# Stores of expanded unit rows issued by ScalarE instead of SP

### What does this kernel compute?

```python
def _gcn_conv(x, W, b, src, dst, norm, n_nodes):      # layer 2, called twice
    h = x @ W
    msg = h[src] * norm[:, None]
    agg = jax.ops.segment_sum(msg, dst, num_segments=n_nodes)
    return agg + b

# layer 4
msgs = feat[src_idx] * affine[:, None]
agg = jax.ops.segment_sum(msgs, dst_idx, num_segments=feat.shape[0])
out = jnp.concatenate([feat, agg], axis=-1) @ mlp_w.T + mlp_b
```

### Which lines change?

ACT itself issues the store of a slot, right behind the emptying and behind a wait for its own count of emptied banks. SP only issues the loads of bytes. Slots, banks, counts and all other waits are as before.

```diff
-            def store_units(p, i, r):
-                sp.wait_ge(e_ev, i * FR + (listed(p) + r + 5))
-                sp.nop(nofuse=True)
-                sp.dma_start(units_dram[ds(i * (FR * UNITS) + r * UNITS, UNITS), 0:UNIT * F], UR[:, r % 4, :]).then_inc(s_ur[r % 4], 16)
-
             def expand_io(p):
                 for b in range(3):
                     load_src(p, b, b)
                 with sp.Fori(0, SROUNDS - 1) as i:
                     for b in range(4):
                         load_src(p, i * 4 + (b + 3), (b + 3) % 4)
-                        for r in range(4 * b, 4 * b + 4):
-                            store_units(p, i, r)
-                for b in range(4):
-                    if b == 0:
-                        load_src(p, SROUNDS * 4 - 1, 3)
-                    for r in range(4 * b, 4 * b + 4):
-                        store_units(p, SROUNDS - 1, r)
+                load_src(p, SROUNDS * 4 - 1, 3)
...
                         act.wait_ge(e_mm, i * FR + (listed(p) + r + 5))
                         act.wait_ge(s_ur[r % 4], i * 64 + 16 * (SGROUPS // 4 * (p - 2) + r // 4 + 1))
                         act_fn(UR[:, r % 4, :], PS[2 + r % 4][:, 0:UNIT * F], ACT.Copy).then_inc(e_ev, 1)
+                        act.wait_ge(e_ev, i * FR + (listed(p) + r + 5))
+                        act.dma_start(units_dram[ds(i * (FR * UNITS) + r * UNITS, UNITS), 0:UNIT * F], UR[:, r % 4, :]).then_inc(s_ur[r % 4], 16)
```

### What did one profiled run look like?

One profiled execution on the slowest core, in us unless ns is written; L12 is line 12 of the kernel. 1 busy time (PEld: TensorE's weight loads), 2 busy tenths in 40 slices (PEclk: granted clock), 3 DMA queues, 4 the chain that ended last, 5 costly groups with the idle time before them and its releaser, 6 DMA issues.

```text
span 9564.5 us, 215672 instructions
## 1 busy us (share of the span) xinstructions
PE 7558.0 (79%) x45189; PEld 6293.9 (66%) x45190; DVE 5735.8 (60%) x18774; ACT 3500.4 (37%) x11044; POOL 4966.0 (52%) x5138
## 2 busy tenths in 40 slices
PE   3788888887466777767699698888898886898887
PEld 2555555555255555555599688776788775888777
DVE  5777777776744444444488645665445666545666
ACT  4555555554122222222211443000343000447994
POOL 2777777776077777777700002775001775004773
PEclk6555555555755555555599899997799998999997
DMA  3555555545022222222277587556487556786554
GB/s 104 148 151 152 153 150 152 153 135 73 21 66 66 65 66 65 66 65 66 62 232 230 173 257 227 157 156 99 145 258 230 157 158 106 222 258 202 157 157 78
DMA packets 916778, 1347.54 MB, mean 141 GB/s; under 512 B 236099, under 2 KB 728861, under 8 KB 916607
## 3 DMA queue, kind: packets, MB, share of 16 engines
q1 hardware_dynamic: 592816, 754.91, 26.2%
q0 software_dynamic: 238880, 579.40, 24.4%
q10 hardware_dynamic: 85040, 12.78, 0.7%
HBM read 810.68 MB, written 535.77 MB: 141 GB/s over the span
## 4 chain that ended last, share of the span: by engine, by line
DMA 29%; issue 24%; POOL 16%; PE 15%; DVE 8%; ACT 3%; DVEq 3%; SPq 1%; POOLq 1%; ACTq 0%
DMA units_dram<-G 13%; PE banks L882 10%; POOL rows_dram L629 10%; DMA BIG<-units_dram,idx_u 8%; DMA G<-table,idx_st 6%; POOL G L568 4%; POOL BIG L577 3%; ACT G L1138 2%; DVE AGG L1322 2%; DVE Z L1345 1%; DVEq L1306 1%; PE banks L899 1%; DMA rows_dram<-H,idx_st 1%; DVE CT L1634 1%; DVE prod L1354 1%
## 5 line engine op out<-in xcount | busy, mean ns | idle before, releaser
L577 POOL DMA_INDIRECT BIG<-units_dram,idx_u x1632 | 1611.8, 988 | 2768.2 <-issue 2619.8
L629 POOL DMA_INDIRECT rows_dram<-H,idx_st x1664 | 1629.3, 979 | 514.6 <-issue 488.9
L568 POOL DMA_INDIRECT G<-table,idx_st x1664 | 1595.6, 959 | 547.4 <-issue 383.7
L882 PE MATMUL banks<-BIG,CT 128*128 128x96 f32 x8704 | 1211.8, 287 | 172.9 <-DVE CT L1634 94.3
L882 PE MATMUL banks<-BIG,S 128*128 128x96 f32 x8704 | 1201.8, 286 | 171.9 <-DVE S L1634 95.5
L882 PEld LDWEIGHTS banks<-BIG,CT 128*128 128x128 f32 x8704 | 1078.3, 197 | 293.0 <-DVE CT L1634 228.0
L882 PEld LDWEIGHTS banks<-BIG,S 128*128 128x128 f32 x8704 | 1076.4, 197 | 281.3 <-DVE S L1634 211.5
L1138 ACT ACTIVATE G<-banks 128x384 f32<-128x384 f32 x1632 | 798.6, 490 | 879.7 <-DMA units_dram<-G 737.5
L707 PE MATMUL banks<-WE,CT 32*128 32x192 f32 x3328 | 791.7, 597 | 392.5 <-DVE Z L1345 368.8
L1634 DVE TENSOR_TENSOR CT<-iota_row,BIG 128x512 f32<-128x512 f32 x1088 | 751.5, 691 | 478.2 <-DMA BIG<-units_dram,idx_u 401.2
L1634 DVE TENSOR_TENSOR S<-iota_row,BIG 128x512 f32<-128x512 f32 x1088 | 750.9, 690 | 377.4 <-DMA BIG<-units_dram,idx_u 342.3
(11 more groups left out here) (287 smaller groups left out, 11633.7 us busy)
## 6 DMA issues: line engine op xcount, KB each, us to landing
units_dram<-G SPq DMA_DIRECT2D x1632, 192.0 KB, 3.2
rows_dram<-blank SPq DMA_DIRECT2D x182, 600.0 KB
BIG<-rows_dram SPq DMA_DIRECT2D x272, 400.0 KB, 3.7
Z<-src_dram SPq DMA_DIRECT2D x306, 256.0 KB, 4.1
BIG<-dst_dram SPq DMA_DIRECT2D x416, 128.0 KB, 3.1
CT<-in_eaT SPq DMA_DIRECT2D x1664, 16.0 KB
G<-table,idx_st POOLq DMA_INDIRECT x1664
rows_dram<-H,idx_st POOLq DMA_INDIRECT x1664, 2.4
```

What stands on the lines that cost most here:

```text
L568: return pool.indirect_dma_start(out=G[:, u, 0:width], out_offset=None, in_=src_table, in_offset=bass.IndirectOffsetOnAxis(ap=idx_st[:, u: ...
L577: pool.indirect_dma_start(out=RD[:, r % DR_SLOTS, :], out_offset=None, in_=units_dram, in_offset=bass.IndirectOffsetOnAxis(ap=idx_u[:, par ...
L629: pool.indirect_dma_start(out=rows_dram, out_offset=bass.IndirectOffsetOnAxis(ap=idx_st[:, u:u + 1], axis=0), in_=MSG[:, u, :], in_offset= ...
L882: last = mm(PS[r % 4][:, 0:F], HOT[r % 4][:, u, :], rows[u], start=(u == 0), stop=(u == UNIT - 1))
```

### What were the times without the change?

| | before |
|---|---|
| median of three runs | 9562.35 us (9559.39 to 9572.4) |
| the profiled execution | 9566.28 us |
| its span | 9564.5 us |
| PE busy | 7558.0 us (79%) |
| DVE busy | 5735.8 us (60%) |
| ACT busy | 3500.4 us (37%) |
| POOL busy | 4966.0 us (52%) |
| emptying of the banks (line 1138), 1632 times | 798.6 us |
| idle of ACT before it, until a store landed | 737.5 us |

### Did it help?

The kernel now needs 3.2% more time.

The changed kernel takes 9868.9 us (9856.88 to 9892.15, four runs) and the kernel before 9567.38 us (9559.39 to 9574.21, four runs): a ratio of 1.0318, interval 1.0297 to 1.034, or 301.5 us more.

What follows compares the result with a forecast made beforehand. It took the round of four slots, emptying and landing, as today's bound. With ScalarE's chain, 544 groups at 1.27 us make 691 us a pass, some 130 us more, 390 us over three passes: 9940 us, range 9770 to 10130 us.

Steps and rivals of the forecast that it cites:

- What bounds the kernel before: Three expansion passes: the round of four slots, emptying and landing, bounds, about 4.1 us for four groups, TensorE close behind.
- The floor of a pass: Expansion passes: TensorE's busy 517.66 us of 567 us is the least a pass can take.
- way to a faster kernel: Passes: issue overlaps the next activation or costs some 0.3 us, group under 1.0 us, kernel 9440 us; chance of faster 0.08.
- The hand-over from ScalarE to SP taken away: Round of the slots: SP's start about 0.2 us after the emptying goes; alone, at most 45 us gained each pass.
- The chain on ScalarE: ScalarE in the passes: emptying, wait and issue in line, 1.27 us a group, 5.1 us for four against 4.1 us.
- The wait: ScalarE between emptying and issue: 0.16 us, and two waits on counts instead of one address raise 1.24 to 1.27 us.
- TensorE's clock: Passes: clock, 0.99 of full speed, falls as TensorE idles a quarter of the time, more than forecast; no chance given.

### Why the prediction held, and which terms were off

**Main cause.** After the change ScalarE issues each store itself, and a group costs ScalarE 0.49 us for the emptying, 0.17 us until its own count lets the issue start, 0.34 us for the issue and 0.17 us to the next start: 1.17 us one behind the other, against 1.02 us a group in the kernel before. The passes grew by 290.3 us, and the kernel by 301.5 us. That the order of the instructions does it, and neither the queue nor the slots, is shown by two kernels with eight slots instead of four and all stores issued by ScalarE: with the store right behind its own emptying 9842.2 us, with the store one group later 9378.29 us. Nor did TensorE hold it up: in the changed kernel a bank's products were done 2.93 us before its emptying began.

**What bounds the kernel before: right.** The prediction named the round of four slots, emptying and landing. With eight slots, SP still issuing and two more waits ahead of the passes, the kernel fell to 0.9808 of its time (0.9792 to 0.9825).

**The floor of a pass: wrong in size.** The prediction took TensorE's busy 517.66 us for it, and so a gain of at most 45 us a pass. With eight slots and SP issuing a pass ran in 486.4 us, 0.896 us a group. Each unbroken stretch of products reads longer than the time by which it holds up the next one: two groups read as 2.02 or 1.95 us with four slots and with eight, but without a pause the next two start 1.79 to 1.86 us after them. With a pause that excess counts as busy time. In the changed kernel, with a pause at nearly each group, the same products read as 589 us. The prediction's way to a faster kernel, 9440 us, was undersized by this; it did not come about.

**The hand-over from ScalarE to SP taken away: right in direction, and small.** The prediction read 0.2 us between the end of the first emptying and SP's issue, and at most 45 us a pass to gain if only this counted. With SP 0.22 us stood there and with ScalarE itself 0.17 us, so only 0.05 us went. The store also landed sooner, 2.7 instead of 3.2 us, with 218 instead of 252 GB/s under way. With ScalarE's order as the bound, neither helped; no run measured the shorter hand-over by itself.

**The chain on ScalarE: right; its terms were 0.1 us too large.** The prediction added up emptying, wait and issue to the next start, 0.49 + 0.16 + 0.59, and took 1.27 us a group. The emptying and the wait came out at 0.49 and 0.17 us. The 0.59 us, taken from two issues of other shapes ahead of the passes that last 0.41 and 0.39 us, came out at 0.34 + 0.17 = 0.51 us. The turn of the loop added some: 0.26 us in every 16 groups, and the mean became 1.194 us. With 1.27 us a pass was to take 691 us; it took 648 us from first to last emptying. Another error ran the other way: today's pass was read as 567 us, from a window wider than the pass, where first to last emptying take 552 us. So 124 us a pass were forecast (rounded to 130 us), not 139 us, and 96.8 us came. The nearness of 9868.9 us to 9940 us is in part the luck of these two, though 139 us a pass would still give 9979 us, inside the range; and the stated terms, 9562 + 390, add up to 9952 us and not to 9940 us.

**The wait: almost free by itself.** With ScalarE waiting for its own count and SP issuing, the kernel took 1.0016 of the time of the kernel before (1.0006 to 1.0025). The idle that was there covered 0.13 us a group; it could not cover the issue as well. With ScalarE issuing only every other store the ratio was 1.0077 (1.0061 to 1.0094), and the bound was a landing again.

**The rivals.** The way to a faster kernel was an issue that overlaps the next emptying or costs only 0.3 us. The issue itself did take only 0.34 us, but the 0.17 us on either side of it kept the group over 1.0 us. An issue that runs beside an emptying does exist: with the store one group behind, the issue lay inside an emptying and emptyings stood 0.67 us apart. It needs a store whose count has been reached before, and the change has none. With four slots that order paid nothing, 1.0307 (1.029 to 1.0325), as the last slot of a burst was held back until the next burst: emptying to issue took 0.84 us in the mean instead of 0.35 us. TensorE's clock, the way to a longer time, was granted at 0.99 to 1.00 of full speed, 2.4 GHz, in all three passes before and after, though TensorE's weight loads paused for 0.20 us in each 1.17 us.

**The queue.** The Trainium skill's page "DMA: Bandwidth & Descriptors", section "Issuing engines are not separate DMA queues", says that transfers started by different engines run on the same 16 DMA engines and that starting them on several "will only save the time on the sequencer it takes to initiate the DMA, which is usually small relative to the DMA itself." The traces agree with the first half, as far as time goes: 9376.07 us with SP issuing and 9378.29 us with ScalarE. As to the second half, the 0.34 us of an issue are small beside 2.7 us of landing; in this kernel the issues, with the steps around them, still decided, because they moved onto an engine where they stand in line with the work.

**What stays open.** With every other store on ScalarE's queue, its stores landed in 3.3 us and SP's in 2.8 us. No run separates the order in which they start from the order in which the two queues are served; in the changed kernel, with one queue for all stores, the median landing differed by slot from 1.9 to 3.7 us. With eight slots the medians by slot buffer were 3.7 to 4.2 us with SP issuing and 4.0 to 4.7 us with ScalarE issuing one group behind, which cost nothing there. Why ScalarE's every other store made the kernel slower by 0.8% instead of faster is therefore not shown.

### What carries over to other kernels?

Before an issue is moved onto a computing engine, add up what that engine does in one step, one piece behind the other: work, wait for its own count, issue, next start. If the sum is more than today's step, its idle share doesn't matter. If the engine must issue, let each store wait for work that lies one step back, and have slots enough for a store held back over a pause. And where the round of a few slots bounds a stage, more slots are the change to try first; here they were worth 2%, while the 0.05 us taken off the hand-over gained nothing in the changed kernel.

### What did the runs show that was not expected?

The products of two groups read as 2.02 or 1.95 us of busy time, but groups can follow each other every 0.896 us (486.4 us / 543). So a busy sum overstated the floor of a pass by 30 us in the kernel before and by 100 us in the changed one. The cost of an issue by ScalarE was 0.34 us here and 0.39 to 0.41 us for other shapes ahead of the passes, and the turn of its loop of 16 groups added 0.26 us.

In the changed kernel the chain of waits put 41.8% of pass 2 on TensorE's products, though a bank's products were done 2.93 us before ScalarE took it up. Where engines wait for counts, the update that came last before a start can belong to later work. What tells is the length of the idle time, 0.68 us each time, and how long the work in question had been done.
